# Repeated, unread products on TensorE ahead of each normalised x, and zero products in its first microseconds, in a two-stream decoder kernel

**Trace summary.** One profiled execution on the slowest core, in us unless ns is written; L12 is line 12 of the kernel. 1 busy time (PEld: TensorE's weight loads), 2 busy tenths in 40 slices (PEclk: granted clock), 3 DMA queues, 4 the chain that ended last, 5 costly groups with the idle time before them and its releaser, 6 DMA issues.

```text
span 145.4 us, 3233 instructions; the slowest of 8 cores (139.9 to 145.4 us)
## 1 busy us (share of the span) xinstructions
PE 116.1 (80%) x1288; PEld 85.1 (59%) x1288; DVE 95.6 (66%) x283; ACT 41.0 (28%) x111; POOL 19.7 (14%) x40
## 2 busy tenths in 40 slices
PE   0488986989768799659893698978887699999990
PEld 0365874668557799557672576755665442393280
DVE  5037979586969857747974558688958432477743
ACT  4420322505033333514352450518050300015000
POOL 4002006500033033332000500000000400000011
PEclk9999999689995999977999659999999857999999
DMA  4469899998200000000000000000000000000001
GB/s 105 116 190 300 250 363 308 323 318 308 113 0 0 0 5 2 0 0 0 5 2 0 0 0 5 0 5 0 0 5 0 0 5 0 0 0 7 0 0 36
DMA packets 4742, 10.06 MB, mean 69 GB/s; under 512 B 1396, under 2 KB 3576, under 8 KB 4216
## 3 DMA queue, kind: packets, MB, share of 16 engines
q1 hardware_dynamic: 3736, 9.43, 20.7%
q10 hardware_dynamic: 992, 0.43, 1.1%
HBM read 9.73 MB, written 0.13 MB: 68 GB/s over the span
## 4 chain that ended last, share of the span: by engine, by line
PE 59%; DVE 20%; ACT 6%; issue 5%; POOL 4%; DMA 3%; SPq 1%; POOLq 0%; DVEq 0%
PE s_S L735 8%; PE f_S L735 5%; PE f_Y L766 4%; PE f_T L747 4%; PE f_S L871 4%; DMA s_yT<-in_xT 3%; DVE f_rz L1189 3%; PE f_T L871 3%; PE s_T L871 2%; PE s_S L871 2%; POOL s_rstd L1426 2%; DVE s_mx L1180 2%; DVE s_P L1183 2%; PE s_T L747 2%; DVE s_x L1238 2%
## 5 line engine op out<-in xcount | busy, mean ns | idle before, releaser
L1426 POOL TENSOR_TENSOR f_rstd<-f_ve,con 128x1 f32<-128x1 f32 x6 | 3.3, 548 | 92.5 <-DVE f_ve L1232 92.5
L975 ACT ACTIVATE f_PT<-f_T 128x512 f32<-128x512 f32 x8 | 4.8, 598 | 26.4 <-PE f_T L747 26.4
L735 PE MATMUL f_S<-f_K,f_Q 128*128 128x256 f32 x24 | 8.1, 472 | 0.7 <-DVE f_K L1121 0.7
L1180 DVE TENSOR_REDUCE f_mx<-f_S 128x8 f32<-128x512 f32 x8 | 5.5, 686 | 4.4 <-PE f_S L735 4.3
L802 PE MATMUL f_M<-con,f_x 128*128 128x128 f32 x5 | 1.7, 335 | 7.8 <-DVE f_x L1238 7.8
L1189 DVE RECIPROCAL f_rz<-f_Y 128x64 f32<-128x64 f32 x8 | 4.5, 558 | 5.1 <-PE f_Y L766 4.6
L990 ACT ACTIVATE f_xT<-f_M 128x128 f32<-128x128 f32 x5 | 1.4, 277 | 22.5 <-PE f_M L802 22.5
L735 PE MATMUL s_S<-s_K,s_Q 128*128 128x256 f32 x24 | 7.6, 447 | 0.0
L747 PE MATMUL f_T<-con,f_P 128*128 128x128 f32 x40 | 6.2, 278 | 1.0 <-ACT f_PT L975 0.7
L735 PEld LDWEIGHTS f_S<-f_K,f_Q 128*128 128x128 f32 x24 | 5.5, 235 | 2.2 <-DVE f_K L1121 0.9
L735 PEld LDWEIGHTS s_S<-s_K,s_Q 128*128 128x128 f32 x24 | 5.5, 235 | 1.8 <-issue 0.6
(11 more groups left out here) (326 smaller groups left out, 297.2 us busy)
## 6 DMA issues: line engine op xcount, KB each, us to landing
tw_sb<-in_ff_tw SPq DMA_DIRECT2D x2, 2048.0 KB
w_sb<-in_moe_w SPq DMA_DIRECT2D x2, 1024.0 KB, 11.6
sq<-in_squares SPq DMA_DIRECT2D x1, 704.0 KB, 12.7
base<-in_ff_w SPq DMA_DIRECT2D x2, 256.0 KB
row<-in_rows SPq DMA_DIRECT2D x1, 388.0 KB, 11.0
sq<-in_squares SPq DMA_DIRECT2D x3, 128.0 KB, 5.0
sq<-in_squares SPq DMA_DIRECT2D x1, 256.0 KB, 7.4
row<-in_rows SPq DMA_DIRECT2D x1, 128.0 KB, 7.3
```

The source lines that it names most:

```text
L735: last = mm(S[:, 256 * qh:256 * qh + 256].rearrange("p (j k) -> p j k", k=SEQ), u.Q[:, 2 * b + qh, :, :].rearrange("p g q -> p (g q)"), (u ...
L975: fn(o, i, ACT.Exp, scale=SCALE).then_inc(s.sem["free_T"], 1)
L1180: v.tensor_reduce(mx, S[:, :].rearrange(rows8, k=SEQ), AX.X, ALU.max).then_inc(s.sem["rowmax"], 1)
L1426: tt(u.rstd[:, :], u.ve[:, :], C("neghalf"), ALU.pow).then_inc(s.sem["rstd"], 1)
```

**Old kernel.**

| what | value |
|---|---|
| time, median of 3 runs | 147.54 us (145.64 to 147.72) |
| profiled execution: its own time, and the span of its slowest core | 147.42 us, 145.4 us |
| spans of the 8 cores, core 0 to 7 | 142.6, 142.4, 143.0, 145.4, 144.8, 141.8, 142.5, 139.9 us |
| granted TensorE clock of core 3 (145.4 us) and of core 7 (139.9 us), mean | 0.918 and 0.962 |
| PE, DVE, ScalarE, GpSimd busy (core 3) | 116.1, 95.6, 41.0, 19.7 us |
| chain of work that ended last | PE 59%, DVE 20%, ACT 6%, issue 5%, POOL 4%, DMA 3% |

**Task.**

```python
x = _layernorm(x + _L0_attn_ref(x, ...))            # a0: causal attention
x = _layernorm(x + _L0_xattn_ref(x, ctx_1024, ...)) # c0: cross attention
x = _layernorm(x + _L0_ffn_ref(x, Wg, W1, W2))      # m0: top 2 of 8 experts
x = _layernorm(x + _L1_attn_ref(x, ...))            # r1: retention with rotary, gated
x = _layernorm(x + _L1_xattn_ref(x, ctx_1024, ...)) # s1: causal attention, c1: cross attention
x = _layernorm(x + _L1_ffn_ref(x, ...))             # f1: MLP whose weights are mixed per batch
```

**Change tried.** The function `program` of PE now starts with 7 bf16 products of a zeroed tile `blank` (128x128 by 128x512) into a bank of stream `s`, which wait only for the zeroing, and does 2 more ahead of stream `s`'s first projection. At each `xt` stage, once bank S of the stream has been read, PE multiplies two weight squares of that block (fp32, 128x128 by 128x128) into bank S a fixed number of times, and only then waits for `x`. Nothing reads these products. The numbers for streams `f` and `s` are 3 and 1 (`a0`), 5 and 1 (`c0`), 9 and 2 (`m0`), 11 and 1 (`r1`), 5 and 1 (`c1`): 33 and 6 in all. The new form of `previous` finds the last earlier signal also for a stage that has none of its own.

```diff
+BUSY_FIRST = 7
+BUSY = {"a0": (3, 1), "c0": (5, 1), "m0": (9, 2), "r1": (11, 1), "c1": (5, 1)}
...
+        self.place = {stage: i for i, stage in enumerate(stages)}
...
     def previous(self, name, stage):
-        ev = self.events[name]
-        i = [s for s, _ in ev].index(stage) - 1
-        return ev[i][1] if i >= 0 else None
+        earlier = [total for other, total in self.events[name] if self.place[other] < self.place[stage]]
+        return earlier[-1] if earlier else None
...
+        blank = sb("blank", [128, 512], BF16)
+        blanked = semaphore("blanked")
...
+            def keep_busy(bank, times):
+
+                for _ in range(times):
+                    mm(bank[:, :], blank[:, 0:128], blank[:, :], start=True, stop=True)
+
+            def repeat_products(bank, l, times):
+
+                for _ in range(times):
+                    mm(bank[:, 0:128], W(l + "q"), W(l + "v"), start=True, stop=True)
...
                         if l == "r1":
                             pe.wait_ge(made, 1)
+                        if l == "a0" and who:
+                            keep_busy(S, 2)
                         wait_source(s, l, k, w)
...
                     elif name == "xt":
 
+                        if due := w.before(s, "free_S", stage):
+                            pe.wait_ge(s.sem["free_S"], due.count)
+                        repeat_products(S, "a0" if l == "m0" else "c0" if l == "f1" else l, BUSY[l][who])
                         if due := w.done(s, "x", ("ln2", l, 0, k)):
                             pe.wait_ge(s.sem["x"], due.count)
...
+            pe.wait_ge(blanked, 1)
+            keep_busy(streams[1].bank["S"], BUSY_FIRST)
             pe.wait_ge(loaded_qk0, 16)
             program(pe, emit)
...
+            v.memset(blank[:], 0.0).then_inc(blanked, 1)
             for s in streams:
                 for u in s.own:
                     v.memset(u.V[:], 0.0)
```

**Predicted.** Kernel bound by PE at a lowered clock behind each wait for a normalised x; stage gains together 10.5 us, less 1.0 us for leftovers, gave 147.5 - 9.5 = 138.0 us, range 133.5 to 143.5.

**After the run.** Run time went down by 3.7%.

The changed kernel takes 141.47 us (median of 4 executions, 141.40 to 141.54), the kernel before 147.08 us beside it: a ratio of 0.963 (95% interval 0.956 to 0.971), or 5.6 us less. The profiled execution took 141.40 us, and the span of its slowest core, core 5, is 139.3 us. Executions in which the cores of one die ran at a lower clock than those of the other are left out of all numbers here.

A forecast was written before the change was run, and what follows sets the result against it.

The forecast's parts named there:

- The products fit their wait: Ahead of the xt stages: stream f's 33 products, about 7.4 us, fit its 7.8 us wait and delay x's transposition little.
- The rival, 39 products at half clock and 154 us: Clock falls anyway; 39 products at 0.43 us take 16.8 us against some 10 us of wait; chance of slower 0.05.
- 1.0 for leftovers: Deduction of 1.0 us for products outlasting their wait and dips staying on some core, since the slowest of eight counts.
- m0 to r1: In stage r1, seven projections each get back 0.21 us at full clock, 1.5 us in all.
- f1, 3.0 forecast: In stage f1, the mixed weights and the small products ahead of them get back 3.0 us at full clock.
- m0, 0.5 forecast: In stage m0, only about 0.5 us comes back, since routing on DVE ends last.
- c0, 1.3 forecast: In stage c0, about 1.3 us comes back, since DVE follows closely.
- r1 to c1, 2.5 forecast: In stage s1, scores and four projections get back 2.5 us at full clock.
- The start, 1.7 forecast: At the cold start, two sets of scores get back 0.85 us each, 1.7 us, with zero products run during the first loads.

**Why the prediction was right in direction and range, and too high in gain.**

**The main cause.** The kernel is faster because TensorE no longer falls to half clock behind most norms. From the norm of m0 to that of r1 every core took 17.8 to 18.2 us before and 16.7 after; from r1 to c1 six of eight took 32.2 to 32.6 and all take 30.7. With the repeated products alone these two stretches were as short as with the whole change and the kernel took 143.45 us; with the zero products alone they stayed long and it took 144.80. The mean granted clock over all cores and executions went from 0.925 to 0.984. The records show it at full speed or at 0.5, so at 2.4 or 1.2 GHz. The Trainium skill ("TensorE: Matmul & The Clock Gate", part 1) says that "the default state is throttled, and activity releases the throttle". The trace agrees: from the norm of m0 to that of c1, where the clock fell behind each wait before, it stayed at full speed on all 8 cores once the waits were filled.

**The products fit their wait: right.** The prediction set stream f's 33 products at 0.22 us each against 7.8 us that PE waits for its `x`. At four of the five norms the transposition came as soon after `x` as before. The rival, 39 products at half clock and 154 us, did not come.

**The sum: too high, by dips that it counted as gone.** The prediction added 10.5 us, took off 1.0 for leftovers and said 138.0 us; 141.47 was measured. The slowest core before against the slowest after, from one transposition of stream f's `x` to the next (us):

| stretch | forecast gain | before | after | gain |
|---|---|---|---|---|
| start to norm of a0 | 1.7 | 23.86 | 22.35 | 1.51 |
| a0 to c0 | 1.3 | 17.22 | 16.82 | 0.40 |
| c0 to m0 | 0.5 | 21.71 | 21.85 | -0.14 |
| m0 to r1 | 1.5 | 18.08 | 16.72 | 1.36 |
| r1 to c1 | 2.5 | 32.58 | 30.64 | 1.94 |
| c1 to the end | 3.0 | 31.94 | 30.93 | 1.01 |
| sum | 10.5 | 145.4 | 139.3 | 6.1 |

- *f1, 3.0 forecast:* the dip is still there on 5 of 8 cores (30.9 us; 29.2 on the other three). It comes not at the wait for `x`, which was filled, but behind the gate products that follow it, where PE waits 0.22 and 0.16 us and the moving operands have 2 columns. Products added in those gaps and in the wait for the routing took the stretch to 29.29 to 29.38 us on every core, and the kernel to 139.4 us.
- *m0, 0.5 forecast:* nothing, and on 4 of 8 cores 1.5 to 2.7 us lost. A faster PE waits longer for the routing, the choice of the experts on DVE (1.78 us, 0.78 before); the clock now falls in that wait, and the expert products behind it have nothing to hide it. With seven products in the wait all cores took 21.8 us.
- *c0, 1.3 forecast:* the size is right (1.2 between cores with the dip and without), but 2 of 8 cores still have it, the slowest among them. They are two of the three cores on which PE stood still for 1.38 us ahead of the late transposition at the norm of a0 (below); with the repeated products alone, where PE did not stand there, none of 8 has the dip. That the one brings the other is not shown: with seven products more in the routing wait one core stood as long and had no dip.
- *r1 to c1, 2.5 forecast:* 1.94. The projections go twice as fast, but then the scores wait for ScalarE to lay out the queries (0.33 us for stream f, 0.24 for s), which the chain now shows.
- *The start, 1.7 forecast:* the zero products alone gave 1.4 in the median, the whole change 0.8. The difference went into the transposition at the norm of a0, which comes 0.26 to 1.36 us after `x` is written, where 0.06 is usual. Moving the four products there to an earlier place in PE's list of instructions left PE standing at the same place of the list; leaving them out removed the standstill and brought the gain of the start back to 1.4 in the median, and one execution took 140.15 us. No core had two dips in that execution (lowest clock 0.986), so its time is not the standstill's price alone.

**Where the step failed:** "1.0 us for products that outlast their wait and for dips that stay on some core, since the slowest of eight counts" was too small. One leftover dip costs 1.2 us in c0, 1.55 in m0 or 1.7 in f1, and in each of four executions the slowest core had a clock of 0.975 or 0.976; in the profiled one, cores at this clock had two dips or one of double length. About every second core (15 of 32) was at or below this clock, and a cost that hits every second core is paid nearly in full when the slowest of eight counts. Seven products added in the routing wait alone show it from the other side: the mean span fell by 0.55 us, the time not at all (141.66 us); in the profiled execution a core with a cold start and the dip of f1 came last.

**What stays open:** why PE stands still near the norm of a0. The traces point to instructions that come late: the matmul instruction ahead of which PE stands (the 216th of its list) starts 2.25 to 2.69 us after the start of the first packet of the instruction queue on all 8 cores of the changed kernel, 2.22 to 2.69 us with the four products moved, and never sooner in any kernel here. The queue moved 11 packets (0.18 MB) instead of 10 (0.16 MB), and the DMA engines were busy 95% to 101% from 16 to 24 us. The kernel with the repeated products alone also moved 11 packets and had no gap; there PE came to the place 2.42 us or more after the packet. The Trainium skill ("Runtime: NRT & Kernel Launch", Instruction fetch mechanics) says that an engine's sequencer fetches its next page of instructions by a DMA queue of its own while it executes the current one. The trace agrees in that there is such a queue; that PE waits for its packet follows from the near-constant distance alone, as the profile names no releaser, and why the packet starts no earlier is not shown. The Trainium skill's section also calls the cost of a page "mostly hidden", where PE stood still for up to 1.38 us in the changed kernel.

**What to carry to other kernels.**

Where a short chain of small operations on other engines makes TensorE wait, look at the granted clock behind the wait, not only at the wait: products that nobody reads cost no time as long as they end before what is waited for (four of five norms here), and here they shortened the stretches behind by 1.4 to 1.9 us (r1, s1). Filling one wait makes PE reach the next one earlier, so look for the next longest wait (here the routing) and for stages of thin work (here the gate columns) in the trace after, and fill these too. With eight cores that are not in step, count a remaining dip that about every second core meets in full, since the slowest core will most likely have it.

**What the runs showed of the hardware.**

- The same program meets the dips differently on each core and in each execution: over 32 cores of four executions of the changed kernel the mean clock is 0.997 to 0.999, 0.985 to 0.988 or 0.975 to 0.976. The Trainium skill ("TensorE: Matmul & The Clock Gate", part 1) says that where the clock changes is "run-variable", since the chip's watch on activity is not tied to the start of the kernel. The trace agrees that it varies; what it varies with, no run here shows.
- The granted clock reads 1.00 in the first 8 us of the profile's views, while the seven zero products there took 3.17 us (0.45 us each) and, in the kernel before, the scores 1.71 us instead of 0.86. The trace has no entry of the clock before its first rise, which is recorded at 9.3 to 12.8 us before and at 3.9 to 7.1 us in the changed kernel. Ahead of that entry the durations tell the clock, not the view.
- Zero products from 1.2 to 4.4 us did not warm every core: in the kernel with seven more products in the routing wait, the first scores of one core still took 1.80 us, and its clock rose at 10.2 us. Of the 48 cores in the six profiled executions with zero products, four rose only at 9.4 to 10.3 us.
- PE does not start the 216th matmul instruction of its list sooner than 2.22 us after the start of the first packet of its instruction queue, on any of 64 cores; where it comes there earlier it stands still, up to 2.35 us, and the profile calls this "issue" or puts it down to an `x` that had long been written.
